# Expert rows of a routed feed-forward: from scattered rows to an inverted routing with gathered rows, and results stored in token order

## The edit

The normalised rows go to DRAM in token order (`xn_d`) as they are made, in the loop before the routing, and no longer to SBUF by ScalarE. The routing is then inverted: for each of the two choices VectorE builds one-hot tiles of the position's unit (56 wide, times the token's number, shifted so that fp16 holds it) and of its place in the unit (128 wide), and 50 matmuls accumulate their products into a table [place, unit] of token numbers. From it VectorE makes two index tables: which token row to fetch (`tokr`), and where the result goes in token order (`desr`; empty places get rows of their own). GpSimd gathers each slot's rows straight into SBUF, three slots ahead, and scatters each slot's results to `y2_d`, ordered by choice and token. The combine reads both results of a tile by one plain DMA from SyncE. At the end of the kernel eight such loads are in flight (before, five pairs of gathers), and each tile of the output is stored on its own by ScalarE's queue. Nine zero-fills of `xs_d` (1 MB each) and one of `ys_d` are gone.

```diff
-        def dispatch_pool(pool, n):
-            pool.wait_ge(s_rt, 2 * n + 1)
...
-                    for m in range(2):
-                        g.indirect_dma_start(xs_d, bass.IndirectOffsetOnAxis(mix[:, z, m, s:s + 1], axis=0),
-                                             stage[:, s, :], None).then_inc(s_dst[s], 16)
-        def combine_pool(pool, n):
...
+        def moe_pool(pool, n):
+            g = nc.gpsimd
+            def gather(k):
+                if k >= 2:
+                    pool.wait_ge(s_mt, n * SLOTS + k - 1)
+                for a, u in enumerate(rows_of(k)):
+                    g.indirect_dma_start(xsr[k % 2][:, a, :], None, xn_d, bass.IndirectOffsetOnAxis(tokr[:, u:u + 1], axis=0))\
+                        .then_inc(s_mrow[k % 2], 16)
+            def scatter(k):
+                pool.wait_ge(s_mo[k % 2], HEAD + n * SR + k // 2 + 1)
+                for a, u in enumerate(rows_of(k)):
+                    g.indirect_dma_start(y2_d, bass.IndirectOffsetOnAxis(desr[:, u:u + 1], axis=0), ysb[k % 2][:, a, :], None)\
+                        .then_inc(s_ys[k % 2], 16)
...
+            pool.wait_ge(s_tok, n + 1)
+            for k in range(3):
+                gather(k)
+            pool.wait_ge(s_dest, n + 1)
+            for k in range(SLOTS):
+                if k + 3 < SLOTS:
+                    gather(k + 3)
+                scatter(k)
```

```diff
+        def invert_rows_pe(pe, n):
+            for m in range(2):
+                for t in range(T):
+                    if t % U == 0:
+                        pe.wait_ge(s_moh, 2 * TI * n + TI * m + t // U + 1)
+                    last = nc.tensor.matmul(pb[3 - m][:, 0:UNITS], mP[:, m, t, :], mU[:, m, t, :],
+                                            start=(t == 0), stop=(t == T - 1))
+            last.then_inc(s_minv, 1)
... in moe_dve, after the positions and the slots' experts:
+            for m in range(2):
+                for t in range(0, T, U):
+                    ts = slice(t, t + U)
+                    ch.step(v.tensor_tensor(mU[:, m, ts, :], posuf[:, m, ts].unsqueeze(2).to_broadcast([128, U, UNITS]),
+                                            iota[:, 0:UNITS].unsqueeze(1).to_broadcast([128, U, UNITS]), ALU.is_equal))
+                    v.tensor_tensor(mP[:, m, ts, :], possf[:, m, ts].unsqueeze(2).to_broadcast([128, U, 128]),
+                                    iota[:, 0:128].unsqueeze(1).to_broadcast([128, U, 128]), ALU.is_equal)
+                    ch.wait()
+                    v.tensor_tensor(mU[:, m, ts, :], mU[:, m, ts, :], pay[:, ts].unsqueeze(2).to_broadcast([128, U, UNITS]),
+                                    ALU.mult).then_inc(s_moh, 1)
...
+            v.tensor_scalar(tokr[:, :], dN, -1.0, float(T * P // 2), ALU.mult, ALU.add).then_inc(s_tok, 1)
...
+            v.scalar_tensor_tensor(desr[:, :], dS, float(T * P // 2), dV, ALU.add, ALU.add).then_inc(s_dest, 1)
```

```diff
... SyncE: the rows' store, and the combine's loads and the output at the end
+                        sp.dma_start(one(xn_v.rearrange("t p d -> p t d"), t), stage[:, 1 + i % 2, :]).then_inc(s_xd[i % 2], 16)
...
+            results_done(sp, 1)
+            for t in range(T):
+                rows = LAST if t == T - 1 else P
+                if t >= 8:
+                    sp.wait_ge(s_cmbd, HEAD + T + t - 8 + 1)
+                sp.dma_start(yg[1][0:rows, t % 8, :, :], y2_v[t, 0:rows]).then_inc(s_ch[t % 8], 16)
... ScalarE
+            for t in range(T):
+                act.wait_ge(s_cmbd, HEAD + T + t + 1)
+                if t < T - 1:
+                    act.dma_start(out_v[:, t, :], x[:, t, :]).then_inc(s_out, 16)
```

More of the change, by code:

```diff
@@ L50 @@
 ROWS = UNITS * HALF
-ZEROS = ROWS // 1024
 EPS = 1e-5
@@ L56 @@
 HEAD = 8
-HEAD_DMA = 16
 class Chain:
@@ L102, in gps_block @@
         hx2_d = dram("hx2_d", [T * P * R, D])
-        xs_d = dram("xs_d", [ROWS + 256, D])
-        ys_d = dram("ys_d", [ROWS + 256, D])
+        xn_d = dram("xn_d", [T * P, D])
+        y2_d = dram("y2_d", [2 * T * P + ROWS, D])
         rec_d = dram("rec_d", [128 * COLS, 2])
@@ L164, in gps_block @@
         cinv = sb("cinv", [128, T, 3 * R], BF16)
-        pcol = sb("pcol", [128, 6])
+        pcol = sb("pcol", [128, 7])
+        pvoid = pcol[:, 6:7]
         pidx0 = pcol[:, 5:6]
@@ L169, in gps_block @@
         toh = accb[:, 0:COLS * R].rearrange("p (c r) -> p c r", r=R)
-        mix = sb("mix", [P, 2, 2, U], I32)
+        pay = sb("pay", [128, T])
+        tokr = sb("tokr", [128, UNITS], I32)
+        desr = sb("desr", [128, UNITS], I32)
         binr = sb("binr", [1, COLS + T], I32)
@@ L189, in gps_block @@
         sm = sb("sm", [128, 1160])
[L191 to L194, removed]
+        rk = Gf[:, 0:T * NE].rearrange("p (t e) -> p t e", e=NE)
+        scn = Gf[:, T * NE:2 * T * NE].rearrange("p (t e) -> p t e", e=NE)
+        sel = Gf[:, 2 * T * NE:5 * T * NE].rearrange("p (m t e) -> p m t e", e=NE, t=T)
         pw = sb("pw", [P, 2, T])
-        pwi = sb("pwi", [P, 2, T], I32)
+        hstf = hst[:, :, :, :].rearrange("p z r d -> p (z r d)")
+        mP = hstf[:, 0:T * 128].bitcast(F16).rearrange("p (m t n) -> p m t n", m=2, n=128)
+        mU = tmpb[:, 4096:4096 + T * UNITS].bitcast(F16).rearrange("p (m t n) -> p m t n", m=2, n=UNITS)
         yg = [accb[:, 3840:6400].rearrange("p (s m d) -> p s m d", m=2, d=D),
@@ L211, in gps_block @@
         onec = ones[0:P, 0:1]
+        pos = sm[:, 384:384 + 2 * T].rearrange("p (m t) -> p m t", m=2)
+        posi, posu, poss = [sm[:, 904 + 2 * T * n:904 + 2 * T * (n + 1)].bitcast(I32).rearrange("p (m t) -> p m t", m=2)
+                            for n in range(3)]
+        posuf, possf = [sm[:, 904 + 2 * T * n:904 + 2 * T * (n + 1)].rearrange("p (m t) -> p m t", m=2)
+                        for n in range(3, 5)]
+        dA, dN, dS, dV = [sm[:, 904 + UNITS * n:904 + UNITS * (n + 1)] for n in range(4)]
+        dG = sm[:, 440:440 + UNITS]
         var = sm[0:P, 356:372]
@@ L247, in gps_block @@
         s_zero = sem("s_zero")
-        s_zd = sem("s_zd")
+        s_xd = [sem(f"s_xd{j}") for j in range(2)]
         s_bn = sem("s_bn")
@@ L336, in gps_block @@
         s_rt = sem("s_rt")
-        s_dsp = sem("s_dsp")
-        s_dix = sem("s_dix")
-        s_dst = [sem(f"s_dst{j}") for j in range(U)]
+        s_moh = sem("s_moh")
+        s_minv = sem("s_minv")
+        s_tok = sem("s_tok")
+        s_dest = sem("s_dest")
+        s_mrow = [sem(f"s_mrow{j}") for j in range(2)]
         s_ml = [sem(f"s_ml{j}") for j in range(2)]
@@ L349, in gps_block @@
         s_ys = [sem(f"s_ys{j}") for j in range(2)]
-        s_cix = sem("s_cix")
         s_cg = [sem(f"s_cg{j}") for j in range(U)]
+        s_ch = s_cg + [sem(f"s_ch{j}") for j in range(U, 8)]
         s_cmbd = sem("s_cmbd")
@@ L369, in gps_block @@
         hx2_v = hx2_d.rearrange("(t p r) d -> t p r d", r=R, p=P)
-        xs_z = xs_d[0:ROWS].rearrange("(n p a) d -> n p (a d)", n=ZEROS, p=128)
+        xn_v = xn_d.rearrange("(t p) d -> t p d", p=P)
+        y2_v = y2_d[0:2 * T * P].rearrange("(m t p) d -> t p m d", m=2, p=P)
         x_v = x_in[0:(T - 1) * P].rearrange("(t p) d -> p t d", p=P)
@@ L470, in hx_dve, with combine_loads @@
                         v.tensor_tensor(acc[:, t, :], pb[4][:, 0:D], bc[:, 3, :], ALU.add).then_inc(s_he[4], 1)
+        groups = [range(0, 2)] + [range(a, min(a + 3, T)) for a in range(2, T, 3)]
+        def combine_loads(sp, k):
+            for t in groups[k]:
+                if t >= U:
+                    sp.wait_ge(s_cmbd, HEAD + t - U + 1)
+                rows = LAST if t == T - 1 else P
+                sp.dma_start(yg[0][0:rows, t % U, :, :], y2_v[t, 0:rows]).then_inc(s_cg[t % U], 16)
         def hx_store(sp, n):
             for t in range(T):
-                if n == 0 and t % 3 == 2 and t // 3 < ZEROS:
-                    sp.dma_start(xs_z[t // 3], zeros).then_inc(s_zd, 16)
+                if n == 1 and t + 2 < len(groups):
+                    combine_loads(sp, t + 2)
                 g = n * T + t
@@ L488, in gps_block @@
         wreg = [tmpb, accb]
-        NLOAD = [2, 4]
+        NLOAD = [1, 3]
         gnnb = [accb[:, 4096:6144], tmpb[:, 0:2048]]
@@ L526, in moe_sp @@
             HC = H[n] // 128
[L527 to L540, removed]
+            sp.wait_ge(s_rt, n + 1)
             def expert(r, h, z):
@@ L544, in expert, with load_first @@
                 return sp.value_load(eidr[0:1, n, bass.ds(slot, 1)], min_val=0, max_val=NE - 1)
-            def load_first(r, h, z, rows=True):
+            def load_first(r, h, z):
                 e = expert(r, h, z)
                 sp.dma_start(mw1(n, z), w1[bass.ds(e, 1)].rearrange("a (k p) h -> (a p) k h", p=128)).then_inc(s_mw1[z], 16)
-                if rows:
-                    load_rows(r, h, z)
                 sp.dma_start(par[0:HC, z, :], b1[bass.ds(e, 1)].rearrange("a (j p) -> (a j) p", p=128)).then_inc(s_ml[z], 16)
@@ L555, in load_first, with load_second @@
```

(163 more changed lines are left out.)

23 lines of the change are left out of this document (6 added, 17 removed).

## The program it belongs to

```python
# 3125 tokens, D = 256, 8 experts, top 2; hidden width 512 in the first block, 1024 in the second
x = x + gnn(...) + mix(...)
x = x + ffn(layernorm(x))

# ffn of the first block (the second: per-expert scale and shift of the rows, gelu instead of relu)
topk_vals, topk_idx = top_k(x @ Wg + bg + bias, 2)
combine = (one_hot(topk_idx, 8) * softmax(topk_vals)[..., None]).sum(axis=1)
h = relu(einsum('td,edh->teh', x, W1) + b1)
y = einsum('teh,ehd->ted', h, W2) + b2
out = einsum('ted,te->td', y, combine)
```

## Baseline

| | us |
|---|---|
| median of 3 runs | 3096.33 (3095.18 to 3100.0) |
| profiled execution | 3095.63 |
| its span | 3093.4 |
| TensorE matmuls busy | 2467.1 (80%) |
| VectorE busy | 1575.8 (51%) |
| GpSimd busy | 1553.3 (50%) |
| ScalarE busy | 780.9 (25%) |
| granted TensorE clock, mean | 0.898 of full speed |

### One profiled run, no edit

One profiled execution on the slowest core, in us unless ns is written; L12 is line 12 of the kernel. 1 busy time (PEld: TensorE's weight loads), 2 busy tenths in 40 slices (PEclk: granted clock), 3 DMA queues, 4 the chain that ended last, 5 costly groups with the idle time before them and its releaser, 6 DMA issues.

```text
span 3093.4 us, 40153 instructions
## 1 busy us (share of the span) xinstructions
PE 2467.1 (80%) x9600; PEld 1614.2 (52%) x9600; DVE 1575.8 (51%) x4869; ACT 780.9 (25%) x2325; POOL 1553.3 (50%) x1666
## 2 busy tenths in 40 slices
PE   6999788788825998997889888788878833999990
PEld 3343454455414875454555555455555513888880
DVE  6856566777631323635666666477767730111113
ACT  2599322233211221210111111111112111223220
POOL 1277677777742003304777777577777743000006
PEclk9999899788757998998899998999999956999995
DMA  6422333333344775435555555533333343566644
GB/s 215 164 73 80 93 105 105 98 105 106 103 110 142 223 224 184 179 124 174 185 182 174 181 185 163 113 105 106 106 103 106 106 121 111 200 218 203 215 164 126
DMA packets 219916, 446.68 MB, mean 144 GB/s; under 512 B 39374, under 2 KB 139064, under 8 KB 209240
## 3 DMA queue, kind: packets, MB, share of 16 engines
q1 hardware_dynamic: 145704, 255.00, 23.7%
q0 software_dynamic: 74032, 189.65, 21.9%
HBM read 326.60 MB, written 117.91 MB: 144 GB/s over the span
## 4 chain that ended last, share of the span: by engine, by line
PE 36%; DMA 9%; POOL 5%; issue 4%; DVE 3%; DVEq 1%; ACT 0%; SPq 0%; POOLq 0%; ACTq 0%
PE pb L703 8%; DMA Gf<-hx_d,gid 8%; PE pb L981 6%; PE pb L968 6%; PE pb L736 6%; PE pb L410 5%; POOL Gf L631 3%; POOL hst L679 1%; PE pb L762 1%; POOL xs_d L659 1%; DVE xc L1099 1%; PE pb L768 1%; PE pb L820 1%; DVE oh L1069 1%; PE pb L775 1%
## 5 line engine op out<-in xcount | busy, mean ns | idle before, releaser
L631 POOL DMA_INDIRECT Gf<-hx_d,gid x1245 | 1195.0, 960 | 570.9 <-issue 360.6
L703 PE MATMUL pb<-Gf,oh 128*128 128x256 f32 (+1 forms) x2490 | 808.4, 435 | 256.9 <-DMA Gf<-hx_d,gid 185.8
L703 PEld LDWEIGHTS pb<-Gf,oh 128*128 128x128 f32 x2490 | 464.0, 208 | 541.7 <-issue 248.6
L1099 DVE TENSOR_TENSOR xc<-xc,pb 128x264 f32 (+1 forms) x830 | 349.0, 421 | 313.5 <-PE pb L703 287.4
L410 PE MATMUL pb<-wcat,xT 128*128 128x512 f32 x900 | 378.4, 575 | 0.8 <-ACT hst L451 0.7
L671 POOL COPY mix<-pwi 128x5 int32 (+1 forms) x20 | 4.1, 234 | 664.4 <-DMA ys_d<-moe 664.4
L1069 DVE TENSOR_SCALAR oh<-iota,dstl,inv 128x128 f32<-128x128 f32 x830 | 297.3, 359 | 0.1
L1017 ACT ACTIVATE moe<-pb,parT 128x256 f32<-128x256 f32 (+1 forms) x384 | 170.0, 447 | 443.9 <-PE pb L968 438.4
L410 PEld LDWEIGHTS pb<-wcat,xT 128*128 128x128 f32 x900 | 169.1, 192 | 185.8 <-issue 182.6
L1099 DVE TENSOR_TENSOR accb<-accb,pb 128x256 f32 x415 | 172.9, 417 | 171.4 <-PE pb L703 165.2
L1792 POOL DMA_INDIRECT rec_d<-accb x146 | 148.7, 1019 | 162.0 <-DVEq L2086 115.0
(11 more groups left out here) (348 smaller groups left out, 3206.6 us busy)
## 6 DMA issues: line engine op xcount, KB each, us to landing
hx_d<-hst SPq DMA_DIRECT2D x75, 1024.0 KB, 4.2
tmpb<-in_L_ffn_W_dram SPq DMA_DIRECT2D x32, 1024.0 KB, 5.2
accb<-in_L_ffn_W_dram SPq DMA_DIRECT2D x32, 1024.0 KB, 5.5
Gf<-hx_d,gid POOLq DMA_INDIRECT x1245, 2.8
tmpb<-in_L_ffn_W_dram SPq DMA_DIRECT2D x32, 512.0 KB, 4.0
accb<-in_L_ffn_W_dram SPq DMA_DIRECT2D x32, 512.0 KB, 4.3
moe<-dl_d SPq DMA_DIRECT2D x52, 256.0 KB, 3.5
ys_d<-moe SPq DMA_DIRECT2D x49, 256.0 KB, 2.2
```

The lines of the kernel that those rows point to most:

```text
L631: nc.gpsimd.indirect_dma_start(G[:, q, 0:D], None, hx2_d if n == 2 else hx_d, bass.IndirectOffsetOnAxis(gid[:, c:c + 1], axis=0)).then_inc ...
L703: nc.tensor.matmul(pb[bank[c % len(bank)]][:, 0:width], oh[:, k % OHN, :], G[:, q, 0:width], start=True, stop=True).then_inc(s_sg, 1)
L1099: v.tensor_tensor(at, at, pb[bank[c % len(bank)]][:, 0:width], ALU.add).then_inc(s_acc, 1)
```

## Expected

The prediction took GpSimd's sequences of 50 indirect DMAs to bound three stretches where TensorE idles. Savings of 40 + 40 + 35 = 115 us gave 2980 us, range 2955 to 3010.

## On the chip

The edit saved 4.9% of the run time.

The changed kernel takes 2942.54 us (median of 4 runs, 2941.78 to 2943.36) against 3098.16 us of the kernel before (4 runs too). The ratio is 0.9505, 95% interval 0.9494 to 0.9516: 155.6 us less. The forecast was 2980 us, range 2955 to 3010: the direction held, the size did not.

A forecast was written before the change was run, and what follows sets the result against it.

The forecast's parts named there:

- this cause and these three places: GpSimd's 50 indirect DMAs in a row bound TensorE's idle stretches ahead of each feed-forward and in the final combine.
- the work that replaces the scatter: Ahead of each feed-forward: positions, one-hot groups, index arithmetic and two gathers, 35 us at most, probably 31.
- the old gap: Ahead of each feed-forward, TensorE idle about 70 and 72 us during GpSimd's scatter; 72 was used in the sum.
- the transfers: At the end: 6.4 MB of plain loads and 3.2 MB of output at 250 GB/s, 38 us.
- the matmuls behind them stay: Expert matmuls after the scatters: unchanged by taking the indirect DMAs off the path; no gain was forecast there.
- the first combine: Combine of the first block: already hides behind matmuls, so it was given nothing.
- Ahead of each feed-forward: 40 us forecast: Both gaps from routing to expert matmuls: probably 31 us of new work against 72, so 40 us saved, twice.
- The ten groups of one-hot work: VectorE ahead of each feed-forward: two operations of 280 elements and one of 640 per group, at most 22 us.
- the rest of the positions: Ahead of each feed-forward: finishing the positions and the slots' experts, about 5 us.
- index arithmetic and first gathers together: Before the expert matmuls: about 3 us for last matmuls and index arithmetic, 5 us for two gathers with landing.
- The end: 35 us forecast: Final combine: 2 us extra scatter, 38 us transfers, 5 us last add and store, against about 80: 35 saved.
- The way to the other side: First feed-forward: GpSimd falls behind, both feed-forwards stretch about 2 us a slot, 128 us, about 3109 us; slower 0.02.

## Afterwards

### Why the prediction was right in its direction and wrong in its size

**The main cause.** GpSimd issued 50 indirect DMAs in a row, one per about 1.3 us, at three places where TensorE or the end of the kernel waited for the last of them: the scatter of rows ahead of each feed-forward, and the gather of results at the end. The change put row gathers and result scatters beside the expert matmuls in their place, and plain loads at the end. That gave 49.6, 49.3 and 39.0 of the 152.1 us by which the span of the profiled execution shrank. It is shown from both sides: with half of the scatter taken out of the kernel before, each gap ahead of the expert matmuls fell from 90.3 to 61.0 and 60.5 us; with 50 indirect gathers put back at the end of the changed kernel, and all else kept, the tail rose from 41.7 to 79.2 us, where it was 80.7 before, and the time from 2942.5 to 2977.4 us. The prediction named this cause and these three places.

**What failed** are terms of its sum, which came to 115 us where 152.1 were measured. Of the missing 37.1 us, 18.9 lie ahead of the two feed-forwards (the work that replaces the scatter priced too high, the old gap taken too short) and 4.0 at the end (the transfers priced too high). Two terms were put at nothing: the first block's expert phase, "the matmuls behind them stay", which got 10.6 us shorter, and the first combine, which gave 3.0. The last 0.6 us are small differences in the other stretches. All the large errors lie to the same side, so none made up for another.

By the Trainium skill, page "Perfetto Trace Analysis", section "DMA Instruction — SWDGE (GPSIMD)", the profiler's end of a DMA that GpSimd issues is the end of descriptor generation, not of the data. The trace agrees: the old scatter's recorded intervals are 0.96 us, and its data landed after 2.4 us in the median. GpSimd went on to the next about 0.36 us after an interval's end, before that landing, so 50 in a row cost 50 times its own work and not 50 landings.

**Ahead of each feed-forward: 40 us forecast, 49 measured.** The forecast set about 31 us (35 at most) of new work against an old gap of 72. Measured, both up to the first transposes in the second block, were 26.0 against 75.3. Two terms were off, both to the same side.

- The ten groups of one-hot work were put at "at most 2.2 us a group, 22 us", in proportion to an operation of 200 elements at 0.37 us. They took 1.46 us a group, 14.6 in all: 640 elements took 0.82 us and 280 took 0.45, 1.7 us for the three, and an operation starts before the one ahead of it has ended (0.37 us after the start of one that takes 0.45). An operation of 8 elements in the same stretch took 0.17 us (start us, duration us):

```profile
2455.71 0.17 DVE L1514 TENSOR_TENSOR sm<-sm 128x8 f32<-128x8 f32 x1
```

So of the 0.37 us for 200 elements some 0.16 are paid once per operation, and about 1.04 ns per element come on top (0.20 us for 192 elements more); a proportion charges the fixed part three times over for 640 elements. By the Trainium skill, page "VectorE: DVE Perf Modes", section "Side-by-side: where the cycles go for N=2048 bf16", an operation in the plain (1x) mode costs one cycle per element at 0.96 GHz plus about 158 cycles for pipe fill, init and decode. An estimate from that page is 0.83 us for 640 elements, and the trace agrees with 0.82. That this term is on the path one to one is shown: with the comparisons made twice, the gaps grew by 12.3 and 12.2 us for 12.3 us of added work.

- The old gap was taken as 72 us, the stretch with no TensorE instruction, which ends with the last scatter's issue. From the same start to the first transposes were 75.3 us, because the last scatter had still to land and the first rows to be loaded.

The other terms held: 4.9 us for the rest of the positions (forecast 5), and 6.5 us for index arithmetic and first gathers together (forecast 8).

**The expert phase of the first block: "the matmuls behind them stay" held, their waits did not.** Nothing was forecast; 10.6 us came. TensorE had waited 11.7 us in 13 places until b1 was there, a 2 KB load of the first layer's bias that stood behind the slot's 256 KB of rows on SyncE's queue, and waited 1.6 us after the rows had moved to GpSimd's queue. With an unused load of the same size put back ahead of b1 the phase took 229.7 us against 222.7 to 223.7 in three kernels without it, with the same load behind b1 only 223.8. That shows 6 to 7 of the 10.6 us; the rest is not settled. By the Trainium skill, page "DMA: Bandwidth & Descriptors", section "Queues, rings and completion order", each DMA engine consumes the descriptors of one ring in order, and SyncE has one ring on each engine. The two runs agree: the same bytes cost 6 to 7 us in front of the small load and about nothing behind it. The row that pointed at this was to be had before: the waits of that stretch name the load of b1. The forecast had only the busy time there (193 of 205 us), and asked only how the phase might get longer. In the second block the matmuls of a slot take twice as long, the phase was busy throughout, and it kept its length (412.4 and 412.8 us).

**The first combine: nothing forecast, 3.0 us came** between the last result and the next layer's first matmul, 14.4 to 11.4. The prediction took this combine to hide behind matmuls. By the two traces its first two tiles stand on the path, as four gathers about 1.3 us apart before and two plain loads after; only later tiles hide. No run tried this apart.

**The end: 35 us forecast, 39.0 measured.** The sum had 2 + 38 + 5 us after the last result and 80 before; measured were 41.7 and 80.7. The term that was too high is the 38 us of transfers, taken at 250 GB/s: from the first load's issue to the last tile's add were 33.6 us (2903.3 to 2936.9). From about 2912 to 2930 us the transfers ran at 375 to 385 GB/s, and they were not the bound there: from 2906.2 to 2930.8 us VectorE added 24 tiles, two operations of 0.48 us each, 23 of 24.6 us. Whether plain loads would have gained as much without eight tiles in flight and a store for each tile was not tried.

**The way to the other side** was that GpSimd would fall behind in the first block's expert phase. It didn't: its 106 us of work there were spread over 223 us, and once the first slot's rows were there, the trace shows TensorE waiting for b1 (1.6 us) and next to nothing else.

### What to carry to other kernels

Indirect DMAs in a row cost GpSimd's time per DMA, here 1.3 us for 128 rows, so their place in the order of work matters more than their number: the changed kernel has 24 more of them, and hides nearly all. Price short vector operations with two rows of different length, a fixed part and a slope, and not in proportion to one. When transfers leave a queue, look for small loads that stood behind them and that someone waits for; the waits of the stretch name them even where the busy share looks full.

### What was not expected of the hardware

The last tile of the output has 53 rows. In the chain that ended last in the changed kernel, its load is the longest piece (start us, us):

```profile
2923.64 12.19 DMA hst<-y_d
```

The whole tiles' loads in the list of DMA issues of the same stretch (KB each, median us to landing):

```profile
hst<-y_d SPq DMA_DIRECT2D x24, 256.0 KB, 7.0
```

106 KB took 12.2 us from issue to landing, where the 256 KB of a whole tile took 7.0 in the median; VectorE waited 5.0 us for it at the very end. Little else moved in its last stretch: from 2932.2 to 2935.5 us the DMA engines moved only 20 to 27 GB/s in all, where they had moved some 380 up to 2930. Why this load is so slow was not tried.

The 50 small matmuls that invert the routing did not raise the granted clock ahead of the expert phase: with 6.4 us of matmuls in 40.7 us it stood at 0.50 of full speed, 1.2 GHz, as it did with 2.4 in 90.3 us. The first slot's 16 matmuls then took 6.4 us (5.6 before, and 5.3 to 6.8 in the kernels made from the changed one, so no effect of the shorter gap can be told), against 3.6 us in the next slot at the full 2.4 GHz.
